# Graph layer with routed experts: node scores and self product from raw x and its transpose, first gathers ahead of the branch

### What is the reference?

```
h   = layernorm(x)
h_s = h @ W_self.T ;  z = h @ W_func.T
e   = leaky_relu([z[a], z[b], w] @ W_att.T)       # a, b: the ends of an edge, w: 64 edge features
alpha = softmax of e over the edges of a segment b
h_new = relu(h_s + segment_sum(alpha * z[a]))     # nodes without edges: relu(h)
x = x + h + h_new
g   = layernorm(x)
gates = top 2 of softmax(g @ router.T), normalized
x = x + sum_e gates_e * (silu(g @ w1_e.T) * (g @ w3_e.T)) @ w2_e.T
```

### What was edited?

The scores are computed from the raw x: the attention vectors are centred (their mean over the features is subtracted), so that the mean of x drops out, and VectorE multiplies the result by 1/std when it takes it from PSUM. The transposed x comes as another input in HBM, loaded in two pieces for tiles 4 to 24; only tiles 0 to 3 are transposed on TensorE. The self product takes the transposed x from that input, tile by tile, with a centred W_self, and 1/std goes into two factors that were there already. The table still holds the normalized rows. Square roots and reciprocals are taken for two tiles at once. The gathers of the first four groups are issued ahead of GpSimd's branch. The loads of `dst_int`, `row_int` and the first edge features are issued behind the stores of the table; settings of VectorE and the stores of the run marks that stood ahead of the branch go into it.

```diff
+BY_PE = 4
+XT_LOADS = ((BY_PE, 9), (13, 12))
+FIRST_GATHERS = BATCH
...
@@ sync: loads of the prologue
+            x_first_load(0)
             sp.dma_start(wf_nat, w_func.rearrange("(k p) c -> p k c", p=P)).then_inc(att_in, 16)
...
+            x_first_load(1)
+            x_first_load(2)
+            xT_first_load(0)
+            x_first_load(3)
+            x_first_load(4)
+            xT_first_load(1)
+            x_first_load(5)
             sp.dma_start(first_of[:, :, :], dst_ends).then_inc(dst_in_now, 16)
-            sp.dma_start(first_i, dst_ends[:, 0, :].to_broadcast([P, GROUPS])).then_inc(dst_in_now, 16)
-            sp.dma_start(dst_int, dst_by_edge).then_inc(dst_in_now, 16)
...
                 sp.wait_ge(z_ready, 2 * (n + 1))
                 sp.dma_start(ztab[a:a + m, :].rearrange("(t p) c -> p t c", p=P), rows[:, a // P:(a + m) // P, :])\
                     .then_inc(z_stored, 16)
-                if n < 2:
-                    vectors_load(n)
-            sp.wait_ge(z_stored, 16 * len(BLOCKS))
-            for n in range(2, W_RING - 1):
+            sp.dma_start(dst_int, dst_by_edge).then_inc(dst_in_now, 16)
+            sp.dma_start(first_i, dst_ends[:, 0, :].to_broadcast([P, GROUPS])).then_inc(dst_in_now, 16)
+            sp.dma_start(row_int[0:GROUPS, :, :], mark_rows).then_inc(row_int_in, 16)
+            for n in range(W_RING):
                 vectors_load(n)
...
@@ sync: the node tiles of the stream
-                sp.dma_start(hnT_in[:, k, :].rearrange("p (c n) -> p c n", n=P), hnT[:, :, cols(j, P)]).then_inc(x_loaded[k], 16)
+                sp.dma_start(xT_in[:, k, :].rearrange("p (c n) -> p c n", n=P), xt[:, :, cols(j, P)]).then_inc(x_loaded[k], 16)
...
@@ gpsimd
+            pool.wait_ge(z_stored, 16 * len(BLOCKS))
+            pool.wait_ge(batch_src_in[0], 16)
+            for k in range(FIRST_GATHERS):
+                gather_group(k, first_gathered)
+
             def in_order():
-                pool.wait_ge(z_stored, 16 * len(BLOCKS))
-
                 def gather(t, k, r):
+                    if isinstance(t, int) and t < FIRST_GATHERS:
+                        return
...
@@ scalar
-            for t in range(TILES + 2):
-                if t < TILES:
-                    root(t)
-                if 0 <= t - 2 < TILES:
-                    hnT_copy(t - 2)
-                if t % 4 == 0 and t >= 8:
-                    s_copy((t - 8) // 4)
+            for t in range(0, TILES, 2):
+                if t < BY_PE:
+                    raw_T_copy(t)
+                    raw_T_copy(t + 1)
+                root(t, min(t + 2, TILES))
...
@@ tensor
-            for t in range(TILES + 3):
-                if t < TILES:
-                    hn_T(t)
-                if t == 2:
-                    pe.wait_ge(att_ready, 1)
-                if t >= 3:
-                    s_of(t - 3)
+            for t in range(1, BY_PE):
+                raw_T(t)
+            pe.wait_ge(centred, 1)
+            for t in range(TILES):
+                s_of(t)
...
@@ vector
+            def s_scaled(n):
+                a, m = BLOCKS[n]
+                lo, hi = a // P, (a + m) // P
+                dve.wait_ge(s1_psum, n + 1)
+                two = ps[5 + n % 2][:, 0:2 * (hi - lo)].rearrange("p (t two) -> p two t", two=2)
+                v.tensor_tensor(rows[:, lo:hi, C], two[:, 0, :], rstd[:, lo:hi], ALU.mult).then_inc(z_ready, 1)
+                v.tensor_tensor(scal_by_tile[:, lo:hi, 0], two[:, 1, :], rstd[:, lo:hi], ALU.mult).then_inc(z_ready, 1)
...
+            pairs = -(-TILES // 2)
+            for u in range(pairs + 1):
+                mine = range(2 * u, min(2 * u + 2, TILES))
+                for t in mine:
+                    if t:
+                        norm(t)
+                if u:
+                    inv_std(u - 1)
+                for t in mine:
+                    mean_var(t)
+                if u == 1:
+                    att_centred()
+                if u == 2:
+                    dve.wait_ge(ones_set, 1)
+                if u:
+                    for t in range(2 * u - 2, min(2 * u, TILES)):
+                        hn_of(t)
+                if u >= 4 and u % 2 == 0:
+                    s_scaled(u // 2 - 2)
...
-                v.tensor_scalar(has_edge[:, cols(j, 1)], den, 0.0, None, ALU.is_gt)
+                v.tensor_scalar(has_edge[:, cols(j, 1)], den, 0.0, rstd[:, cols(j, 1)], ALU.is_gt, ALU.mult)
```

More of the change, by code:

```diff
@@ L364, in build @@
         rstd_ready = sem("rstd_ready")
-        hn_ready = sem("hn_ready")
-        hnT_psum = sem("hnT_psum")
-        hnT_ready = sem("hnT_ready")
+        raw_T_psum = sem("raw_T_psum")
+        raw_T_ready = sem("raw_T_ready")
+        xT_first = [sem(f"xT_first{k}") for k in range(len(XT_LOADS))]
+        wf_summed = sem("wf_summed")
+        first_gathered = [sem(f"first_gathered{k}") for k in range(FIRST_GATHERS)]
         s1_psum = sem("s1_psum")
@@ L444, in way_sem @@
                 return way.enter_context(nc.semaphore(name))
-            z_gathered = [way_sem(f"z_gathered{k}") for k in range(AHEAD)]
+            z_gathered = first_gathered + [way_sem(f"z_gathered{k}") for k in range(FIRST_GATHERS, AHEAD)]
             with_s1 = way_sem("with_s1")
@@ L472, in build @@
             src_dst_loaded = [way_sem(f"src_dst_loaded{k}") for k in range(LOADS)]
-            load_gathered = [way_sem(f"load_gathered{k}") for k in range(LOADS)]
+            load_gathered = first_gathered + [way_sem(f"load_gathered{k}") for k in range(FIRST_GATHERS, LOADS)]
             dst_here_now = way_sem("dst_here_now")
@@ L697, in _ @@
             sp.dma_start(router_sb[:, :, :], router.rearrange("(k p) c -> p k c", p=P))\
                 .then_inc(weights_in, 16)
[L700 to L706, removed]
@@ L707, in _, with marks_store @@
-            sp.wait_ge(marks_stored, 16 * 6)
-            sp.dma_start(out[DUMP:OUT_ROWS, :], zero_rows[:, :]).then_inc(dump_stored, 16)
+            sp.wait_ge(pool_consts, 13)
+            sp.dma_start(out[DUMP:OUT_ROWS, :], zero_rows[:, :]).then_inc(dump_stored, 16)
+            def marks_store():
+                sp.wait_ge(row_marks_ready, 2)
+                for i in range(2):
+                    sp.dma_start(marks_tab[i, 1:QE + 1, :].rearrange("(g c) e -> g (c e)", c=KG),
+                                 row_marks[0:GROUPS, i, :]).then_inc(marks_stored, 16)
+                    for edge in (0, QE + 1):
+                        sp.dma_start(marks_tab[i, edge:edge + 1, :], zero_rows[0:1, 0:P]).then_inc(marks_stored, 16)
+                sp.wait_ge(marks_stored, 16 * 6)
@@ L834, in _, with gather_group @@
             nc.gpsimd.memset(rows[:, :, C + 1:ZR], 1.0).then_inc(ones_set, 1)
+            def gather_group(k, landed):
+                for c in range(KG):
+                    nc.gpsimd.indirect_dma_start(
+                        out=zg[:, k * KG + c, :], out_offset=None, in_=ztab,
+                        in_offset=bass.IndirectOffsetOnAxis(
+                            ap=src_here[:, k // BATCH, k % BATCH * KG + c:k % BATCH * KG + c + 1], axis=0))\
+                        .then_inc(landed[k], 16)
+            pool.wait_ge(z_stored, 16 * len(BLOCKS))
+            pool.wait_ge(batch_src_in[0], 16)
+            for k in range(FIRST_GATHERS):
+                gather_group(k, first_gathered)
             def in_order():
-                pool.wait_ge(z_stored, 16 * len(BLOCKS))
                 def gather(t, k, r):
+                    if isinstance(t, int) and t < FIRST_GATHERS:
+                        return
                     pool.wait_ge(batch_src_in[k // BATCH], 16 * (r + 1))
@@ L847, in gather @@
                     held(pool)
[L848 to L853, removed]
+                    gather_group(k, z_gathered)
                 run(pool, GROUPS, AHEAD, GROUPS // AHEAD, [(0, gather)])
             def general():
-                pool.wait_ge(z_stored, 16 * len(BLOCKS))
+                for k in range(FIRST_GATHERS):
+                    pool.wait_ge(first_gathered[k], 16 * KG)
                 pool.wait_ge(edge_score_ready, len(PARTS))
@@ L916, in _, with root, raw_T_copy @@
         def _(act):
[L917 to L925, removed]
-                                     ps[t % 4][:, 0:C].rearrange("p (c n) -> p c n", n=P), ACT.Copy)\
[L927 to L934, removed]
+            def root(a, b):
+                act.wait_ge(stats_ready, b)
+                nc.scalar.activation(std[:, a:b], mv2a[:, a:b, 1], ACT.Sqrt, bias=eps[:, 0:1]).then_inc(std_ready, 1)
+            def raw_T_copy(t):
+                act.wait_ge(raw_T_psum, t + 1)
+                nc.scalar.activation(xT[:, :, t * P:(t + 1) * P],
+                                     ps[t % 4][:, 0:C].rearrange("p (c n) -> p c n", n=P), ACT.Copy)\
+                    .then_inc(raw_T_ready, 1)
             def s2_copy(n):
@@ L1170, in _ @@
             mm, tr = nc.tensor.matmul, nc.tensor.transpose
[L1171 to L1177, removed]
```

(87 more changed lines are left out.)

113 lines of the change are left out of this document (61 added, 52 removed).

### What did one profiled run look like?

How to read it: one execution, slowest core, us unless ns; L and a number is a source line. 1 busy time by engine, 2 the same in 40 slices (tenths; PEclk the granted TensorE clock), 3 DMA queues, 4 the chain that set the end, 5 groups by cost and what they waited for, 6 DMA issues and landing times.

```text
span 1025.0 us, 19409 instructions
## 1 busy us (share of the span) xinstructions
PE 843.5 (82%) x4512; PEld 705.4 (69%) x4513; DVE 628.1 (61%) x2241; ACT 454.8 (44%) x1066; POOL 587.0 (57%) x554
## 2 busy tenths in 40 slices
PE   7945879975775677677757978999999999999995
PEld 6802445654664556556546866899999999999994
DVE  6544556565665677866667859656566565656553
ACT  4323243454656545654654753333434343443331
POOL 1277777777777777777777102635465453545332
PEclk9967998988888788878978988999999999999998
DMA  7577666556555555545554225443443522222221
GB/s 249 173 245 256 192 203 186 145 148 211 137 147 146 132 141 144 142 132 152 140 150 134 73 79 182 119 116 74 94 87 72 127 42 42 40 39 42 37 42 20
DMA packets 81158, 128.87 MB, mean 126 GB/s; under 512 B 21372, under 2 KB 56705, under 8 KB 80593
## 3 DMA queue, kind: packets, MB, share of 16 engines
q0 software_dynamic: 30720, 69.90, 29.2%
q1 hardware_dynamic: 43161, 51.59, 16.1%
q10 hardware_dynamic: 7200, 6.56, 1.9%
HBM read 106.86 MB, written 17.86 MB: 122 GB/s over the span
## 4 chain that ended last, share of the span: by engine, by line
PE 63%; DVE 10%; DMA 10%; POOL 6%; issue 6%; DVEq 2%; ACT 1%; SPq 0%; POOLq 0%; ACTq 0%
PE bank L1457 20%; PE bank L1394 14%; PE bank L1503 8%; DMA early<-ztab,early 7%; POOL early L849 6%; PE bank L1355 3%; PE bank L1491 3%; PE bank L1510 3%; PE bank L1181 2%; PE bank L1197 2%; PE bank L1263 2%; PE bank L1266 2%; DVE acc L1930 2%; PE bank L1234 1%; DVE early L1873 1%
## 5 line engine op out<-in xcount | busy, mean ns | idle before, releaser
L849 POOL DMA_INDIRECT early<-ztab,early x416 | 396.9, 954 | 166.9 <-issue 122.6
L1457 PE MATMUL bank<-split_w,operands 128*128 x1344 | 247.0, 327 | 1.2 <-DVE operands L2070 1.2
L1394 PE MATMUL bank<-early,W 128*128 128x258 f32 x832 | 231.6, 430 | 6.4 <-DVE W L1907 6.0
L1457 PEld LDWEIGHTS bank<-split_w,operands 128*128 128x128 f32 x1344 | 210.0, 189 | 5.0 <-issue 2.6
L1394 PEld LDWEIGHTS bank<-early,W 128*128 128x128 f32 x832 | 170.6, 215 | 54.6 <-issue 24.8
L896 POOL DMA_INDIRECT xg<-ttab,slot_rows x56 | 58.3, 1042 | 220.7 <-DVE late L2111 153.1
L1070 ACT ACTIVATE W<-early 128x128 f32<-128x128 f32 x208 | 91.0, 484 | 122.6 <-PE bank L1394 114.2
L1355 PE MATMUL bank<-ident,early 128*16 128x128 f32 x104 | 23.9, 376 | 125.9 <-DVE early L1890 125.9
L889 POOL DMA_INDIRECT out_rows<-late,slot_rows x56 | 90.4, 1614 | 37.3 <-DVE late L2111 16.5
L1355 PEld LDWEIGHTS bank<-ident,early 128*16 128x16 f32 x104 | 10.4, 120 | 137.5 <-DVE early L1890 134.3
L1150 ACT ACTIVATE late<-bank 128x384 f32<-128x384 f32 x56 | 27.4, 489 | 171.2 <-PE bank L1457 165.5
(11 more groups left out here) (244 smaller groups left out, 1422.0 us busy)
## 6 DMA issues: line engine op xcount, KB each, us to landing
W<-in_wt SPq DMA_DIRECT2D x26, 512.0 KB, 4.3
W<-in_experts SPq DMA_DIRECT2D x40, 266.5 KB, 2.9
early<-ztab,early POOLq DMA_INDIRECT x416, 2.8
W<-in_experts SPq DMA_DIRECT2D x3, 2132.0 KB, 8.4
early<-in_x SPq DMA_DIRECT2D x26, 128.0 KB, 2.2
early<-ztab SPq DMA_DIRECT2D x25, 128.0 KB
early<-late SPq DMA_DIRECT2D x25, 128.0 KB
out_rows<-early ACTq DMA_DIRECT2D x25, 128.0 KB, 1.9
```

Of the source, the lines that this page charges most:

```text
L849: nc.gpsimd.indirect_dma_start(out=zg[:, k * KG + c, :], out_offset=None, in_=ztab, in_offset=bass.IndirectOffsetOnAxis(ap=src_here[:, k / ...
L1394: last = mm(ps[2 + k // 2 % 2][:, 0:ZR], prob_hot[:, k % 3, c * P:(c + 1) * P], zg[:, k * KG + c, :], start=(k % 2 == 0 and c == 0), stop= ...
L1457: last = mm(bank[:, 0:n], x[:, (k % 2 * KC + c) * P:(k % 2 * KC + c + 1) * P], split_w[:, bass.ds(at + (part + w + c * H), n)], start=(i = ...
```

### What were the times without the change?

| | before |
|---|---|
| median of 3 runs | 1028.69 us (1027.0 to 1029.04) |
| the profiled execution: its time, its span | 1026.83 us, 1025.0 us |
| PE busy | 843.5 us (82%) |
| PEld busy | 705.4 us (69%) |
| DVE busy | 628.1 us (61%) |
| POOL busy | 587.0 us (57%), of which 396.9 us are the 416 gathers |
| ACT busy | 454.8 us (44%) |
| DMA | 128.87 MB, mean 126 GB/s |

### What was expected?

GpSimd's gathers were taken to bound the kernel until about 566 us, starting once the table is stored. Storing it at 35.5 instead of 42.6 us brings the first gather 7 us sooner: 1021.5 us, range 1015 to 1027.5.

### What happened to the run time?

Run time stayed within half a per cent, down by 0.48%.

| | before | after |
|---|---|---|
| median | 1028.69 us (7 runs, 1027.0 to 1031.45) | 1022.75 us (7 runs, 1021.43 to 1024.78) |
| ratio, 95% interval | | 0.9952 (0.9936 to 0.9968) |
| profiled execution: time, span | 1026.83, 1025.0 us | 1021.92, 1020.1 us |
| PE / PEld / DVE / ACT / POOL busy | 843.5 / 705.4 / 628.1 / 454.8 / 587.0 us | 841.9 / 700.7 / 629.8 / 444.9 / 588.8 us |
| DMA | 128.87 MB | 131.61 MB |

A forecast was written before the change was run, and what follows sets the result against it.

The forecast's parts named there:

- The path from the prologue to the end: Prologue to end: time before the table's last store lands moves the end nearly one for one, through GpSimd's 416 gathers.
- Which engine limits the new prologue: Prologue: VectorE at 0.85 us a tile, 21 us for 25 tiles against 29.5, limits the gain to about 8 us.
- the first gather: End of the prologue: GpSimd's first gather goes out near 36.5 us, 7 us sooner.
- TensorE's new pace: Prologue: TensorE keeps 0.65 us a tile for scores and drops 0.53 for transposes on 21 tiles, 11.1 us.
- the table as stored: End of the prologue: the table would be stored at about 35.5 us instead of 42.6.
- 9.6 MB: Prologue's queues: x, transposed x, weights and table stores need 33 us from 2.2 us on, at 291 GB/s.
- The work behind the branch: GpSimd's branch: flag, marks and edge scores move, but are covered by 20 us of gathers placed ahead.
- the ring: Stream: scores must keep up with twelve groups, 60 us of gathers; consumers missing it was the strongest way to slower, 1034 us.
- the time of the stream: Gather stream after the prologue: nothing else expected to change.

The follow-up runs named there:

- the sooner start: Changed kernel with ScalarE's table load forced ahead of its first copy and the attention vectors centred before VectorE's wait for the first standard deviations: 1024.42 us, ratio 0.996.
- the cheaper form of the scores: Changed kernel with the sooner start, the two vectors stationary, 512 nodes streaming through, and transposed x split into 8 and 13 tiles: 1024.23 us, ratio 0.9955.

### Why was the prediction right?

**In short.** 1021.5 us was forecast, 7.2 less than before, and 1022.75 measured, 5.9 less. The path from the prologue to the end was right. Which engine limits the new prologue was not, and the first gather came out as forecast because errors cancelled.

**The main cause.** The change gains because TensorE no longer transposes 21 of the 25 tiles ahead of the stored table. With these transposes alone put back, their results unused and everything else of the change kept, TensorE's pace went back from 0.86 to 1.17 us a tile, the last store was issued at 38.7 us instead of 32.0, the first gather at 43.6, and the kernel took 1030.19 us, a ratio of 1.0013 (1.0001 to 1.0025) to the kernel before. Nothing of the 5.9 us was left.

**The path was right.** It was said that GpSimd's 416 gathers run without a gap and so hand every microsecond of the prologue on to the end. Measured: with the first gather moved from 36.4 to 46.5 us, by nothing but putting the first gathers behind the branch, the kernel took 1033.56 us, a ratio of 1.0060 to the kernel before against the changed kernel's 0.9952. That is about 11 us for 10.1 us.

**The size of TensorE's new pace was wrong, and luck hid it.** The prediction kept 0.65 us a tile for the scores and dropped 0.53 for the transposes, so that VectorE with 0.85 would be the limit. The 0.65 was what the score product took between transposes. By itself it takes 0.86 us a tile (21.51 us for 25), so dropping 0.53 us of work saved 0.31 us. The kernel before already showed it in the scores of its last three tiles, which have no transposes between them: 2.57 us, 0.86 each. TensorE stayed the last engine: VectorE's last row was done at 28.4 us and the last scores at 31.7. Since 0.86 is almost VectorE's 0.85, the sum came out the same.

**The first gather was forecast to 0.1 us** (36.5, measured 36.4), and the table as stored at 35.5 us, from 9.6 MB at 291 GB/s. It was stored at 36.1 us: the last store took 4.12 us to land instead of the 3.39 of before. The gather then followed in 0.3 us, not in the 1 us that was kept for it, so the two errors cancelled. The 9.6 MB are not what set the time either. Without the 2.75 MB of the transposed x the first gather went out at 36.8 us, and the queues moved 377 GB/s in the busiest stretch. What counts of the queues is how the last stores land. With half of the score product left out, the last store was issued 2.7 us sooner and landed 6.7 us later instead of 4.1, and the first gather stayed at 36.3 us. With the loads behind the stores held back as well it landed in 5.4 us. With only those loads held back 4.0 us were measured, where the changed kernel had 4.1 and 4.6 in two profiles; the first gather did not come sooner for it (36.6 us).

**The work behind the branch was covered, as said.** The flag is written at 44.6 us in the changed kernel, 5 us later than before, and the 20 us of gathers ahead of the branch hide that. Later settings and stores of marks did not count either: with them put back ahead of the branches the first stream operation of VectorE came 3.0 us later, and the ratio was 0.9963 (0.995 to 0.9977). The consumers kept up with the ring: in the changed kernel GpSimd's waits for TensorE's sums make 3.7 us in 12 pieces, 0.3 us each like the gap between any two gathers.

**The gain was 5.9 us instead of 7.2.** Between the two profiled executions it was 4.9 us: the first gather gained 7.2, the stream took 1.5 us longer (524.2 against 522.8) and the rest 0.8 us. A second profile of the changed kernel had 524.0 us; ten profiles of kernels that start early average 524.5 and four that start late 522.9. That the time of the stream would stay the same was the term that was off, by about 1.6 us. In the two profiles the difference lies in the gathers themselves, 398.7 us busy against 396.9, and not in the time between them. Why is not settled, and no experiment here was made for it. The self product from raw x and the centring of W_self were not tried alone; with the transposes back, they and all the other parts together gave nothing.

### What carries over to other kernels?

The duration of an operation between others is not its duration alone: on an engine whose weight loads overlap the neighbour's matmuls, count what a stage takes per tile, and expect less than the rows of the removed work. Such a pace may already stand in the profile before, at the end of a loop where one of the two works has run out. Where a prologue has three limits within a few microseconds of each other, taking away one is worth only the distance to the next; here the half product, the sooner start and the cheaper form of the scores were each worth nothing. Stores that are ready sooner but closer together land later after their issue, and so do stores with loads right behind them (3.4 to 6.7 us here). Moving a load out of the way can make a later branch late; then the work that does not depend on the branch has to go ahead of it.

### What did the runs show of the hardware that was not expected?

- The same four records of the score product take 0.65 us of TensorE's chain between transposes and 0.86 us one after another, at a granted clock of 1.00 in both.
- The last store of the table, 129 KB, took 3.39 us to land in the kernel before, 4.1 to 5.3 us in seven profiles with loads issued right behind it, 5.37 us as the third of three stores issued within 1.1 us, and 6.72 us with both.
- With 3.01 us of waiting for data, in the kernel that has the two vectors stationary and 512 nodes streaming through, the granted clock fell to 0.50 (1.2 GHz), and a block that had taken 1.88 us took 3.57.
- GpSimd needed 1.8 us from the written flag to its first gather behind the branch; VectorE 4.7 us from its last setting to the first work behind it.
- ScalarE's table load took 1.28 us, and its square root started 0.02 us behind it (load at 7.91, square root at 9.21). The Trainium skill, "ScalarE: Activation LUTs", section "What ACT_TABLE_LOAD costs", gives the same 1.28 us but adds a drain of 1.38 us; no such drain is in this trace.
